# Two of four token tiles of each state weighted on ScalarE and added by accumulating DMA, in a fused state-space block on one core

**Profiler page.** The page is one execution under the profiler, slowest core; times in us unless marked ns, Lnnn a source line. Parts: engine busy times, 40 slices in busy tenths (PEclk is TensorE's granted clock), DMA queues, the critical chain, the costliest instruction groups (busy, mean ns, idle before and its releaser), DMA issues. The chain is left out here.

```text
span 4670.9 us, 53883 instructions
## 1 busy us (share of the span) xinstructions
PE 4037.4 (86%) x17664; PEld 2493.5 (53%) x17664; DVE 4481.1 (96%) x5729; ACT 2974.2 (64%) x4899; POOL 3508.6 (75%) x2188
## 2 busy tenths in 40 slices
PE   5788988988998888988988988988988988988866
PEld 3455555555555555555555555555555555555544
DVE  1899999999999999999999999999999999999995
ACT  3566766666766666766666766666766666766653
POOL 2777777787887777887787877777877777877773
PEclk8799999999999999999999999999999999999978
DMA  1011110111110111110111110111110111110110
GB/s 67 28 41 46 50 48 30 50 49 47 51 51 28 50 46 50 50 50 29 50 46 50 50 46 33 50 46 50 51 46 32 50 46 51 50 46 33 41 41 23
DMA packets 73304, 209.42 MB, mean 45 GB/s; under 512 B 6273, under 2 KB 6529, under 8 KB 72642
## 3 DMA queue, kind: packets, MB, share of 16 engines
q1 hardware_dynamic: 73026, 205.98, 12.7%
HBM read 171.35 MB, written 34.60 MB: 44 GB/s over the span
## 5 line engine op out<-in xcount | busy, mean ns | idle before, releaser
L434 POOL TENSOR_TENSOR dbx<-u,b_all 128x2048 f32<-128x2048 f32 x512 | 2332.8, 4556 | 0.1
L471 ACT ACTIVATE dec<-dt,neg_a 128x512 f32<-128x512 f32 x2048 | 1416.8, 692 | 1394.8 <-DVE h L602 1373.3
L602 DVE TENSOR_TENSOR_SCAN h<-dec,state,dbx 128x512 f32<-128x512 f32 x1536 | 1957.4, 1274 | 5.8 <-POOL dbx L434 5.0
L703 PEld LDWEIGHTS h_tok<-eye,h 128*128 128x128 f32 x8192 | 1013.0, 144 | 1415.4 <-DVE h L602 644.7
L703 PE MATMUL h_tok<-eye,h 128*128 128x128 f32 x8192 | 1293.7, 282 | 472.6 <-DVE h L602 401.1
L618 DVE SCALAR_TENSOR_TENSOR xs<-h_tok,bc_tok,xs 128x512 f32<-128x512 f32 x2048 | 1493.0, 729 | 10.7 <-PE h_tok L703 10.0
L753 PE MATMUL ring<-mixed,w_k 128*128 128x512 f32 x2048 | 1007.1, 606 | 39.2 <-DVE mixed L652 39.2
L753 PE MATMUL ring<-w_r,mixed 128*128 128x512 f32 x2048 | 993.6, 594 | 0.0
L602 DVE TENSOR_TENSOR_SCAN h<-dec,dbx 128x512 f32<-128x512 f32 x512 | 621.7, 1215 | 14.3 <-ACT dec L471 12.6
L392 POOL TENSOR_TENSOR xs<-xs,gated 128x512 f32<-128x512 f32 x256 | 326.9, 1283 | 333.6 <-DVE gated L666 330.4
L753 PEld LDWEIGHTS ring<-mixed,w_k 128*128 128x128 f32 x2048 | 351.7, 195 | 261.8 <-issue 259.1
(11 more groups left out here) (54 smaller groups left out, 3017.3 us busy)
## 6 DMA issues: line engine op xcount, KB each, us to landing
b_all<-scratch_b SPq DMA_DIRECT2D x256, 512.0 KB, 3.7
xs<-in_x SPq DMA_DIRECT2D x32, 1024.0 KB, 5.3
out_y<-xs SPq DMA_DIRECT2D x32, 1024.0 KB, 5.4
w_k<-in_wk_t SPq DMA_DIRECT2D x1, 1024.0 KB
w_r<-in_wr_t SPq DMA_DIRECT2D x1, 1024.0 KB
h<-in_wv_t SPq DMA_DIRECT2D x1, 1024.0 KB
scratch_b<-bc_t SPq DMA_DIRECT2D x64, 16.0 KB
w_x<-in_xp_t SPq DMA_DIRECT2D x1, 192.0 KB
```

The lines of the kernel that those rows point to most:

```text
L434: pool.tensor_tensor(dbx[:, n % 2], u[:], b_n, ALU.mult).then_inc(dbx_ready, 1)
L471: act.activation(dec[:, unit % 2], dt[:, j % 2, g], ACT.Exp, scale=neg_a[:, g, n:n + 1]).then_inc(dec_ready, 1)
L602: dve.tensor_tensor_scan(h[:, n % 2, g], dec[:, unit % 2], dbx[:, n % 2, g], 0.0 if j % PER_BATCH == 0 else state[:, n, g:g + 1], ALU.mult ...
L703: ins = pe.transpose(h_tok[:, unit % 2, g * P:(g + 1) * P], h[:, m % 2, g, t * P:(t + 1) * P], eye[:])
```

**Old kernel.**

| | before |
|---|---|
| timed runs, median (range) | 4675.17 us (4675.11 to 4675.82) |
| profiled execution, own time | 4672.72 us |
| its span in the profile | 4670.9 us |
| VectorE (DVE) busy | 4481.1 us, 96% |
| TensorE (PE) busy | 4037.4 us, 86% |
| GpSimd (POOL) busy | 3508.6 us, 75% |
| ScalarE (ACT) busy | 2974.2 us, 64% |
| DVE busy in 145 us from 2000 us on | 144.85 us |
| bytes moved by DMA | 209.42 MB, mean 45 GB/s |

**Task.**

```python
def ffn(x):        # per sequence; x_prev is x one token earlier
    xr = mu_r * x + (1.0 - mu_r) * x_prev
    xk = mu_k * x + (1.0 - mu_k) * x_prev
    r = sigmoid(xr @ W_r)
    return r * (square(relu(xk @ W_k)) @ W_v)

def attn(x):       # N = 16 states for each of 512 channels
    dt_r, Bm, C = split(x @ x_proj_w.T + x_proj_b, [64, 64 + 16], axis=-1)
    dt = softplus(dt_r @ dt_proj_w.T + dt_proj_b)
    dA = exp(einsum('bld,dn->bldn', dt, -exp(A_log)))
    dBX = (dt * x)[..., None] * Bm[:, :, None, :]
    # h[t] = dA[t] * h[t-1] + dBX[t] along the tokens
    return einsum('bldn,bln->bld', h, C)

x = x + 0.5 * ffn(layernorm(x))
x = x + attn(layernorm(x))
x = x + 0.5 * ffn(layernorm(x))
```

**Change tried.** C's weighting of a state's four token tiles is shared out: VectorE keeps tiles 0 and 1 (`sum_column`), and ScalarE scales tiles 2 and 3 into a buffer `weighed` (`weigh`), three deep, which GpSimd then adds to `xs` with one accumulating DMA per state (`accumulate`). TensorE turns the tiles in the order 0, 2, 1, 3, so that VectorE and ScalarE take `h_tok` by turns. `h` and `dbx` become three deep. Softplus of dt becomes one activation over all four groups, in the place of Abs, Relu, Exp, Ln and an addition on GpSimd. The V products use plain float32 in one pass, in the place of three passes over operands that were split into two float32r parts. B is loaded for one state at a time, not two; loads, stores and some pieces are put at other places in the order.

```diff
-BG = 2
+BG = 1
+H_DEEP = 3
+DBX_DEEP = 3
+W_DEEP = 3
...
-SUM_LATER = 4
+SUM_LATER = 6
+WEIGH_LATER = 7
+BEGUN_LATER = 4
...
-PE_STEPS = {"T": 1, "Z": 1, "K": DG, "R": DG, "V": 3 * DG, "P": DG, "C": 1, "D": 1}
-ACT_STEPS = {"T": 2, "Z": 1, "K": 3, "R": 1, "V": 0, "P": 2, "C": 1, "D": 2}
+PE_STEPS = {"T": 1, "Z": 1, "K": DG, "R": DG, "V": DG, "P": DG, "C": 1, "D": 1}
+ACT_STEPS = {"T": 2, "Z": 1, "K": 2, "R": 1, "V": 0, "P": 2, "C": 1, "D": 1}
...
+TILES = (0, 2, 1, 3)
...
-            def step_sizes(it, j):
-
-                for g in range(DG):
-                    pool.wait_ge(log_done, after(DG * j + g + 1))
-                    pool.tensor_tensor(dt[:, j % 2, g], dt[:, j % 2, g], relu[:, g], ALU.add).then_inc(
-                        dt_ready, 1)
-
-            def split_key(it, j, which, k):
...
             def drive(it, j, n):
 
-                if (at := after(DG * (N * j + n - 1))) is not None:
+                if (at := after(DG * (N * j + n - DBX_DEEP + 1))) is not None:
                     pool.wait_ge(scanned, at)
...
+            def accumulate(j, m):
+
+                k = N * j + m
+                pool.wait_ge(weighed_done, WEIGHED * (k + 1))
+                if k > 0:
+                    pool.wait_ge(landed, 16 * k)
+                pool.dma_start(xs[:, j % RING, 2:4], weighed[:, k % W_DEEP], accum_op=ALU.add).then_inc(landed, 16)
...
+                    j, m = divmod(N * (it.i - 1) + slot - BEGUN_LATER, N)
+                    if 0 <= j < chunks:
+                        accumulate(j, m)
...
+            def weigh(it, j, unit):
+
+                m, q = divmod(unit, TT)
+                k, t = N * j + m, TILES[q]
...
+                act.wait_ge(h_turned, N * TT * j + unit + 1)
+                if k >= W_DEEP:
+                    act.wait_ge(landed, 16 * (k - W_DEEP + 1))
+                act.activation(weighed[:, k % W_DEEP, t - ON_VECTOR], h_tok[:, q % 2], ACT.Copy,
+                               scale=bc_tok[:, j % 2, t, N + m:N + m + 1]).then_inc(weighed_done, 1)
+
+            def step_sizes(it, j):
+
+                for g in range(DG):
+                    act.wait_ge(*read_through(it, j, "D", g))
+                act.activation(dt[:, j % 2], dt[:, j % 2], ACT.Softplus).then_inc(dt_ready, 1)
...
-                    if (at := after(TT * (N * j + n - 1))) is not None:
+                    if (at := after(TT * (N * j + n - H_DEEP + 1))) is not None:
                         dve.wait_ge(h_turned, at)
...
-                    if phase >= SUM_LATER and it.has(1):
-                        sum_column(it, it.i - 1, phase - SUM_LATER)
...
+                    if (phase - SUM_LATER) % 2 == 0:
+                        if phase >= SUM_LATER and it.has(1):
+                            sum_column(it, it.i - 1, phase - SUM_LATER)
...
-                if (at := after(N * TT * j + unit - 1)) is not None:
-                    pe.wait_ge(summed, at)
+                if (at := after(2 * k + q // 2)) is not None:
+                    pe.wait_ge(weighed_done if q % 2 else summed, at)
...
-                    return ((key_low if part == 1 else key_high)[:, c, cols].bitcast(F32R),
-                            (w_v_low if part == 2 else w_v_high)[:, c].bitcast(F32R))
+                    return key[:, c, cols], w_v[:, c]
```

More of the change, by code:

```diff
@@ L25 @@
 AHEAD = 1
-SUM_LATER = 4
+SUM_LATER = 6
+WEIGH_LATER = 7
+BEGUN_LATER = 4
+STORE_AT = 5
+LOAD_AT = 6
+LN_LATER = 11
+ON_VECTOR = 2
+WEIGHED = 2
 PHASES = 4 * N
@@ L31, in some @@
     return [(piece, k, lag) for k in ks]
-ORDER = (some("K1", 0, 3) + some("R1", 0, 0, 1, 2, 3)
-         + some("T2", 2, 0) + some("V1", 0, 0) + some("T2", 2, 1) + some("V1", 0, 1) + some("T2", 2, 2)
-         + some("V1", 0, 2) + some("T2", 2, 3) + some("V1", 0, 3)
+ORDER = (some("K1", 0, 0, 1, 2, 3) + some("R1", 0, 0, 1, 2, 3)
+         + some("V1", 0, 0) + some("T2", 2, 0) + some("V1", 0, 1) + some("T2", 2, 1) + some("V1", 0, 2)
+         + some("T2", 2, 2, 3) + some("V1", 0, 3)
          + some("K2", 2, 0, 1, 2, 3)
@@ L44 @@
          + some("T1", -1, 0) + some("V2", 2, 0) + some("T1", -1, 1) + some("V2", 2, 1)
-         + some("T1", -1, 2) + some("V2", 2, 2) + some("T1", -1, 3) + some("V2", 2, 3)
-         + some("K1", -1, 0, 1, 2))
-PE_COST = {"T": 0.8, "Z": 0.5, "C": 0.3, "V": 0.25}
-PE_STEPS = {"T": 1, "Z": 1, "K": DG, "R": DG, "V": 3 * DG, "P": DG, "C": 1, "D": 1}
-ACT_STEPS = {"T": 2, "Z": 1, "K": 3, "R": 1, "V": 0, "P": 2, "C": 1, "D": 2}
-LATER = dict(T=0, Z=1, K=1, R=1, V=0, P=1, C=0, D=0, mix=1)
-LOGARITHMS = 4
-STATS_SLOT = 9
+         + some("T1", -1, 2) + some("V2", 2, 2) + some("T1", -1, 3) + some("V2", 2, 3))
+PE_COST = {"T": 0.8, "Z": 0.5, "C": 0.3}
+PE_STEPS = {"T": 1, "Z": 1, "K": DG, "R": DG, "V": DG, "P": DG, "C": 1, "D": 1}
+ACT_STEPS = {"T": 2, "Z": 1, "K": 2, "R": 1, "V": 0, "P": 2, "C": 1, "D": 1}
+LATER = dict(T=0, Z=1, K=1, R=1, V=0, P=1, C=0, D=1, mix=1)
+SOFTPLUS_LATER = 2
+STATS_SLOT = 10
 KIND = {"1": 0, "2": 1, "Z": 2}
 LAGS = range(-1, 4)
+TILES = (0, 2, 1, 3)
 def timetable():
@@ L68, in timetable @@
     pool = [[] for _ in range(N)]
-    begun_at, filled_at, read_at, split_at, normed_at = {}, {}, {}, {}, {}
+    begun_at, filled_at, read_at, normed_at = {}, {}, {}, {}
     steps = [(lag, p, k, s) for p, k, lag in ORDER for s in range(PE_STEPS[p[0]])]
@@ L85, in give_pool @@
     def give_pool(at, what, k):
-        slot = at // 4 + 1
+        slot = at // 4 + DBX_DEEP - 1
         pool[slot % N].append((slot // N, what, k, 0))
-        return 4 * slot - 1
+        return 4 * (slot - DBX_DEEP + 2) - 1
     for p, k in in_turn:
@@ L109, in timetable @@
             read_at[p, k] = give_pool(at, "A" + p[1], k)
-    for kind, at in (("2", 2 * PHASES + SUM_LATER), ("Z", read_at["V1", TT - 1] + 1), ("1", -PHASES + 4 * STATS_SLOT)):
+    for kind, at in (("2", 2 * PHASES + LN_LATER), ("Z", read_at["V1", TT - 1] + 1), ("1", -PHASES + 4 * STATS_SLOT)):
         for s in range(TT + 1):
@@ L118, in timetable, with check_order @@
         normed_at[kind] = at
-    check_order(begun_at, filled_at, read_at, split_at, normed_at)
+    check_order(begun_at, filled_at, read_at, normed_at)
     return pe, act, dve, pool
-def check_order(begun_at, filled_at, read_at, split_at, normed_at):
+def check_order(begun_at, filled_at, read_at, normed_at):
     for piece in ("T1", "T2", "Z"):
@@ L132, in check_order @@
         assert begun_at["K" + which, 0] > max(read_at["T" + which, g] for g in range(DG)), ("K", which)
-        assert begun_at["V" + which, 0] > max(split_at["K" + which, g] for g in range(DG)), ("V", which)
+        assert begun_at["V" + which, 0] > max(read_at["K" + which, g] for g in range(DG)), ("V", which)
     assert begun_at["P", 0] > max(read_at["Z", g] for g in range(DG))
@@ L186, in macaron_kernel @@
         w_k = sb("w_k", [P, DG, D])
-        w_v_high = sb("w_v_high", [P, DG, D])
-        w_v_low = sb("w_v_low", [P, DG, D])
+        w_v = sb("w_v", [P, DG, D])
         w_x = sb("w_x", [P, DG, PROJ])
@@ L206, in macaron_kernel @@
         carry = sb("carry", [P, 2, 2, DG])
-        relu = sb("relu", [P, DG, T])
-        key_high = sb("key_high", [P, DG, T])
-        key_low = sb("key_low", [P, DG, T])
+        key = sb("key", [P, DG, T])
         gate = sb("gate", [P, TT, D])
@@ L218, in macaron_kernel @@
         b_all = sb("b_all", [P, 2, BG, T])
-        dbx = sb("dbx", [P, 2, DG, T])
-        h = sb("h", [P, 2, DG, T])
-        w_v_raw = h[:, 0]
+        dbx = sb("dbx", [P, DBX_DEEP, DG, T])
+        h = sb("h", [P, H_DEEP, DG, T])
+        weighed = sb("weighed", [P, W_DEEP, 2, D])
         state = sb("state", [P, N, DG])
@@ L263, in macaron_kernel @@
         summed = sem("summed")
+        weighed_done = sem("weighed_done")
+        landed = sem("landed")
         def after(value):
@@ L307, in _ @@
             for dst, src in ((eye[:], ident), (mu[:, 0], mu_r), (mu[:, 1], mu_k), (b_x[:], xp_b),
[L308 removed]
+                             (neg_a[:], a_log), (w_k[:], wk_t), (w_r[:], wr_t), (w_v[:], wv_t), (w_x[:], xp_t),
                              (w_dt[0:RANK, :], dt_t), (w_dt[RANK:RANK + 1, :], dt_b)):
@@ L321, in body @@
             def body(it):
[L322 to L332, removed]
+                for group in range(2, N // BG):
+                    if group == STORE_AT and it.has(3):
+                        j = it.i - 3
+                        sp.wait_ge(x_added, TT * (ffn_number(1, j) + 1))
+                        sp.dma_start(dram_chunk(out, j), xs[:, j % RING]).then_inc(stored, 16)
+                    if group == LOAD_AT and it.has(-1):
+                        j = it.i + 1
+                        if it.has(3):
+                            sp.wait_ge(stored, 16 * (it.i - 2))
+                        sp.dma_start(xs[:, j % RING], dram_chunk(x, j)).then_inc(x_in[j % RING], 16)
+                    if it.has(1):
                         sp.wait_ge(dbx_ready, after(N * (it.i - 1) + BG * (group - 1)))
@@ L413, in driving_terms @@
```

(109 more changed lines are left out.)

25 lines of the change are left out of this document (2 added, 23 removed).

**Predicted.** VectorE was taken to bound the kernel: 4675 us less 666 us for moved sums gives about 4010 us, plus 160 us of stalls makes 4170 us, with a range from 4020 to 4390 us.

**After the run.** New time over old: 0.963, so faster.

The changed kernel takes 4502.55 us (4501.52 to 4502.83, four runs) against 4675.36 us: a ratio of 0.963, with a 95% interval of 0.9613 to 0.9647. It is faster by 173 us; 505 us were forecast, and the time lies outside the range of 4020 to 4390 us.

The account below looks back on a forecast made before the run.

Parts of the forecast that it names:

- VectorE bounds the kernel before, and the move takes 666 us off it: State sums on VectorE: 1,024 of 2,048 move off it at 0.65 us each, 666 us, all on the path setting the end.
- The other engines fit under VectorE's 4010 us, by their totals: ScalarE reaches 3330 us, TensorE saves about 490 of 4037 us, GpSimd keeps 3020 us plus issues of under 1.9 us each.
- V in one float32 pass saves about 490 us of TensorE: V products on TensorE: three passes of 0.33 us each give way to one of 0.49 us, the K products' price.
- 160 us for waits, for decays and for dbx: VectorE's stalls: two-deep decays, paired scans and a fuller ScalarE make it wait for a decay or dbx; 4%, 160 us allowed.
- Slower if an accumulating transfer with its issue took 9.3 us: Accumulating transfers: if each waits for the one before to land, 512 would set 4760 us; chance of slower 0.07.

**Why the prediction was wrong.**

**The main cause.** Taking 1,024 of the 2,048 state sums off VectorE is what made the kernel faster: with all four sums put back on VectorE and the rest of the change kept, it took 4727 us against 4503 us. But VectorE was then no longer the bound all the time. The engines go through the phases in step, tied by tiles that are two deep (a decay from ScalarE, a turned tile `h_tok` from TensorE), and the longest load changes from stretch to stretch. With K, R and V for the products with W_k, W_r and W_v: in one iteration VectorE was busy without a gap in a stretch of V, TensorE in a stretch of K and the start of R, and in the stretch of R with Z, P, C and D TensorE was 95%, ScalarE 91% and VectorE 82% busy. VectorE's idle time rose from 190 to 635 us, so 445 us of new waits took back most of a relief of 615 us: 200 us of them end with a turned tile, 137 us with a decay, 65 us with a V product and 28 us with ScalarE's part of `mixed`.

Shown by runs: leaving out half of K's matmul steps brought 107 us, and leaving out half of V's, which took as much off TensorE's busy time but mostly where VectorE is the bound, brought 46 us. With half of K's and R's steps left out, a quarter of ScalarE's weighing kept and no table loads around softplus, the time was 4189 us, 314 us less, and VectorE's wait for turned tiles fell from 139 to 24 us in the 3000 us from 1000 us on. It is chance that these 314 us are near the miss of 333 us, since the runs also take out work that the forecast had counted. The miss itself is made up of 51 us by which the relief fell short of 666 us and 285 us by which the waits went beyond 160 us.

Point by point:

- *VectorE bounds the kernel before, and the move takes 666 us off it.* Right in kind. Each sum moved relieved 0.60 us of VectorE, not 0.65 us: 618 us between the run with all four sums on VectorE and the changed kernel.
- *The other engines fit under VectorE's 4010 us, by their totals.* This is the step that failed. For TensorE the total was itself wrong: about 3550 us were forecast, and 4104 us were measured, above 4010. For ScalarE the total was about right (3255 us measured, 3330 forecast) and told nothing, because in the stretch of Z, P, C and D it was busy for 29 of 32 us. GpSimd did fit (3484 us). A total below the bound does not mean a load below it in each stretch.
- *V in one float32 pass saves about 490 us of TensorE.* Wrong: V took 987 us after 994 us. The price was read off a row that counts two records for one float32 step, so it was half of the true one. This alone is not the miss: with V cut by half, 46 us came back.
- *160 us for waits, for decays and for dbx.* The term of the sum that was mis-sized; 445 us were measured. The largest part, the wait for a turned tile from TensorE, rose from 10 to 210 us, and the prediction had it at nothing; the wait for dbx was 7 us before and 3 us after. The wait for decays, which the prediction did name, rose from 13 to 151 us. In each chunk a table load of 1.28 us, softplus of 1.91 us and another table load of 1.28 us stand in one block in which no decay starts. With Exp, which needs no loads there, the kernel took 74 us less. The kernel before had the same 64 loads, 82 us, in a block of about the same length, and VectorE waited 13 us for decays in the whole run: other pieces stood between its scans there. The smaller number of sums is not all of it, for with all four sums on VectorE and the new block kept, VectorE still waited 72 us for decays. This is about what makes the rest of the change, without the move, 52 us slower than the kernel before; it is read from the waits, and no run took the loads out of that kernel.
- *Slower if an accumulating transfer with its issue took 9.3 us.* It did not: 0.94 us of GpSimd and 4.8 us from issue to landing. With the transfers left out the kernel took 4485 us, 17 us less.

On the table loads, the Trainium skill's page "ScalarE: Activation LUTs", section "Table sets: the hidden batching unit", says to batch activations by table set rather than by function. The traces agree with the reason: Exp, Tanh and the copies of a chunk ran without a load, and Softplus had one on either side. The Trainium skill's page "ScalarE activation tables: per-element evaluation and per-set limits", section "What a function is on this engine", gives 1283 ns for a load between functions of different sets, and the trace has 1,283 ns.

What stays open: with all three reliefs VectorE still idles 4188 - 3826 = 362 us of the span, 172 us more than before, and the largest part of these waits in the middle is for decays (79.8 us of 3000 us). Whether more buffers for decays or for turned tiles would win time in the changed kernel was not tried, nor whether the softplus block would be hidden if it stood where VectorE has other pieces to do.

**What to carry to other kernels.**

When work is taken off the engine that bounds a pipeline in lockstep, compare the loads of the engines stretch by stretch, not over the run: the gain ends in each stretch where the next engine is full, and a block on another engine that used to be hidden (here two table loads and a wide activation) comes into view. Take a matmul's price from busy time over the program's own count of matmuls, since the trace may hold two records for one. Removing the same amount of work at two places, once where the suspect engine is full and once where it is not, tells a bound by stretch from a bound by totals.

**What the runs showed of the hardware.**

A float32 matmul of 128x128 by 128x512 is recorded twice, and its one pass cost as much as three float32r passes: 987 us against 994 us for the same 256 products. The issue of an accumulating transfer of 512 KB takes GpSimd 0.94 us, and the records of the instructions behind it are longer: `dbx` took 4,754 ns on average and the saving of the state 439 ns, against 4,556 and 201 ns before. With the transfers left out they are back:

```profile
L420 POOL TENSOR_TENSOR dbx<-u,b_all 128x2048 f32<-128x2048 f32 x512 | 2324.8, 4541 | 0.2
...
L406 POOL TENSOR_TENSOR state<-h,ones 128x4 f32<-128x4 f32 x509 | 101.1, 199 | 505.7 <-DVE h L591 504.6
```

These lengths do not add up, for a longer record begins while the issue is still running; one that begins after the issue has its old length. The timeline of GpSimd in the changed kernel shows both:

```profile
2142.57 0.88 POOL L427 DMA_DIRECT2D xs<-weighed  x1
2143.18 0.51 POOL L405 TENSOR_TENSOR state<-h,ones 128x4 f32<-128x4 f32 x1
...
2170.40 0.93 POOL L427 DMA_DIRECT2D xs<-weighed  x1 [0.28 <-issue]
2171.38 0.19 POOL L405 TENSOR_TENSOR state<-h,ones 128x4 f32<-128x4 f32 x1
```

By its busy time, in which overlaps count once, a transfer costs GpSimd (3484 - 3057 + 51) / 512 = 0.93 us in this kernel, where 51 us are the short instructions that stand in for the transfers in the run without them; the profile does count these issues on GpSimd as busy. The time of that run was 17 us shorter.
